# A 512-step recurrence: keys spread by bf16 matmuls, queries by a broadcasting DMA, one of two state sums on GpSimd

**Profile.** The page is one execution under the profiler, slowest core; times in us unless marked ns, Lnnn a source line. Parts: engine busy times, 40 slices in busy tenths (PEclk is TensorE's granted clock), DMA queues, the critical chain, the costliest instruction groups (busy, mean ns, idle before and its releaser), DMA issues. The chain is left out here.

```text
span 5311.3 us, 62804 instructions
## 1 busy us (share of the span) xinstructions
PE 3334.4 (63%) x13327; PEld 1777.4 (33%) x13379; DVE 2924.1 (55%) x7433; ACT 1456.3 (27%) x3018; POOL 1406.5 (26%) x2673
## 2 busy tenths in 40 slices
PE   7644445454567869995784965984784961111567
PEld 5211111111333445553343642232342531000345
DVE  1698989989646421113553234745642128999432
ACT  2433333333323411111441113642341210000121
POOL 0477777777501000000211011000101014444000
PEclk9877767677778979997897987997896985555678
DMA  2000000000012110000313112101213000000000
GB/s 80 25 0 0 0 0 0 0 0 0 8 43 84 39 37 18 18 0 23 96 51 115 58 33 82 55 21 45 83 39 115 22 29 12 0 0 0 17 17 16
DMA packets 110442, 170.44 MB, mean 32 GB/s; under 512 B 16146, under 2 KB 81171, under 8 KB 109971
## 3 DMA queue, kind: packets, MB, share of 16 engines
q1 hardware_dynamic: 89410, 131.62, 8.2%
q10 hardware_dynamic: 17874, 29.40, 1.5%
q0 software_dynamic: 3072, 8.39, 0.5%
HBM read 127.43 MB, written 40.11 MB: 32 GB/s over the span
## 5 line engine op out<-in xcount | busy, mean ns | idle before, releaser
L1236 DVE TENSOR_REDUCE sm_MX<-sm_at 128x1 f32<-128x512 f32 (+3 forms) x784 | 488.3, 655 | 225.6 <-PE sm_at L1115 132.3
L559 PE MATMUL cell_kb<-KN,cell_sel 128*128 128x512 f32 x512 | 339.8, 753 | 369.3 <-ACT cell_sel L635 369.3
L665 POOL TENSOR_TENSOR cell_SQ<-cell_S,cell_QB 128x128 f32<-128x128 f32 x1024 | 507.5, 517 | 8.6 <-ACT cell_S L648 8.5
L673 POOL TENSOR_TENSOR cell_BS<-cell_S,BT 128x128 f32<-128x128 f32 x1024 | 413.5, 407 | 324.7 <-ACT cell_S L648 295.3
L648 ACT ACTIVATE cell_S<-cell_T 128x128 f32<-128x128 f32 x1024 | 313.4, 310 | 635.4 <-DVE cell_T L608 622.3
L563 PE MATMUL cell_qb<-QR,cell_sel 128*128 128x512 f32 x512 | 331.9, 735 | 243.7 <-ACT cell_QB L630 243.7
L1218 ACT ACTIVATE sm_EX<-sm_bt 128x1024 f32<-128x1024 f32 (+2 forms) x416 | 371.9, 922 | 268.1 <-PE sm_bt L1134 197.0
L1564 PE MATMUL ex_first<-XT,ex_w 128*128 x896 | 407.7, 599 | 24.9 <-DMA ex_w<-in_e_w 14.2
L1111 PE MATMUL sm_at<-sm_KS,sm_QS 96*128 96x512 bf16 (+3 forms) x1024 | 304.5, 348 | 128.2 <-DMA sm_KS<-split_k 99.1
L608 DVE TENSOR_TENSOR cell_T<-cell_BS,cell_T 128x128 f32<-128x128 f32 x1024 | 376.6, 409 | 0.2 <-issue 0.2
L863 POOL TENSOR_TENSOR hd_parts<-hd_R,hd_parts 128x512 bf16<-128x512 f32 x64 | 74.2, 1159 | 1097.4 <-ACT hd_parts L889 1097.4
(11 more groups left out here) (343 smaller groups left out, 5783.5 us busy)
## 6 DMA issues: line engine op xcount, KB each, us to landing
sp_w<-in_e_w ACTq DMA_DIRECT2D x28, 1024.0 KB, 8.9
split_q<-hd_parts SPq DMA_DIRECT2D x96, 128.0 KB
split_k<-hd_parts SPq DMA_DIRECT2D x96, 128.0 KB
sm_QS<-split_q SPq DMA_DIRECT2D x64, 192.0 KB
sm_KS<-split_k SPq DMA_DIRECT2D x64, 192.0 KB
ex_w<-in_e_w SPq DMA_DIRECT2D x12, 768.0 KB, 6.8
tok_xg<-in_xk SPq DMA_DIRECT2D x4, 2048.0 KB, 9.5
sm_QS<-split_q SPq DMA_DIRECT2D x64, 128.0 KB
```

The costliest lines, as they stand in the source:

```text
L559: pe.matmul(kb[pp % 4][:], sel[:], KN[:, 2 * pp:2 * pp + 2, :], start=True, stop=True).then_inc(kb_ready, 1)
L665: pool.tensor_tensor(SQ[:, t, c, :], S[t % 2][:, c, :], QB[(t // 2) % 2][:, t % 2, c, :], ALU.mult).then_inc(sq_done, 1)
L673: pool.tensor_tensor(h4(BS[:, c, :]), h4(S[(t + 1) % 2][:, c, :]), BT[:, c * CH:(c + 1) * CH, ds(TL * i + t, 1)].to_broadcast([P, CH, HD]) ...
L1236: dve.tensor_reduce(MX[hg % 2][:, qt, heads[0]:heads[-1] + 1], at[(NA * hg + i) % 2][:, 0:len(heads) * n] .rearrange("p (h k) -> p h k", k=n),
```

**Timings so far.**

| what | value |
|---|---|
| time, median of 3 runs | 5315.17 us (5311.64 to 5316.34) |
| span of the profiled execution | 5311.3 us |
| TensorE clock granted, mean of the span | 0.797 |
| first to last matmul of the input stage | 87.0 to 173.7 us |
| recurrence, first to last output reduction | 180.7 to 1409.6 us |
| VectorE, mean of one: L589, L597, L601, L608, L578 | 281, 282, 279, 409, 406 ns |
| GpSimd, mean of one: L673, L665 | 407, 517 ns |
| ScalarE, mean of one: L648 | 310 ns |

**Task.**

```python
S0 = jnp.zeros((b, h, n, n), x.dtype)              # b=4, h=8, n=32
def step(S, inp):
    k, v, q, beta = inp
    kn = k / (jnp.linalg.norm(k, axis=-1, keepdims=True) + 1e-06)
    retrieved = jnp.einsum('bhij,bhj->bhi', S, kn)
    delta = v - retrieved
    S = jnp.tanh(beta[..., None] * S + delta[..., None] * kn[..., None, :])
    Sq = jnp.einsum('bhij,bhj->bhi', S, q)
    out = Sq * jax.nn.silu(Sq)
    return (S, out)
S_final, outs = jax.lax.scan(step, S0, (k_all, v_all, q_all, beta_all))   # 512 steps
```

**Modification.** In the input stage the keys are normalized tile by tile in natural row order, split into three bf16 parts whose sum is the fp32 key, and written to DRAM, as are the queries. In the recurrence, one fixed selector of 12 rows (3 parts x 4 batches) spreads and adds the three parts in one bf16 matmul; queries come by a DMA that broadcasts each batch's rows to 32 partitions, a block of 16 steps at a time, double buffered. The second chain's outer product goes to PSUM; the first chain's stays in SBUF, and its sum moves from VectorE to GpSimd. The values `v` are placed half a block at a time and ahead.

```diff
@@ stage_cell_inputs
+                for n, (q, b) in enumerate(tiles):
+                    rows = slice(q * P, (q + 1) * P)
+                    sp.wait_ge(q_copied, n + 1)
+                    sp.dma_start(queries_d[b, rows, :], QS[n % NB][:]).then_inc(q_stored[n % NB], 16)
+                    sp.wait_ge(low_ready, n + 1)
+                    sp.dma_start(keys_d[:, b, rows, :].rearrange("c t d -> t c d"), PK[n % NB][:]) \
+                        .then_inc(k_stored[n % NB], 16)
...
+                for n in range(NT + 2):
+                    if n < NT:
+                        act.wait_ge(kq_mm, n + 1)
+                        if n >= NB:
+                            act.wait_ge(ss_ready, n - NB + 1)
+                        act.activation(sq[n % NB][:], bank[2 + n % NB][:, 0:D], ACT.Square).then_inc(sq_ready, 1)
...
+                        act.activation(QS[n % NB][:], bank[2 + n % NB][:, D:2 * D], ACT.Copy).then_inc(q_copied, 1)
+                        roots(n)
+                    if 1 <= n <= NT:
+                        high(n - 1)
+                    if n >= 2:
+                        mid(n - 2)
@@ stage_cell
-        T2 = s.sb("T2", [P, NCH, CW])
+        T2 = [s.sb(f"T2{c}", [P, CW]) if c in POOL_SUMS else s.ps(f"T2{c}", [P, 512]) for c in range(NCH)]
...
+                def load(i, f, again):
+                    if again:
+                        sp.wait_ge(kb_ready, NP2 * (i - 1))
+                    sp.dma_start(KP[f][:].rearrange("p t d -> p (t d)"),
+                                 keys_d[:, :, ds(TL * i, TL), :].rearrange("c b t d -> (c b) (t d)")) \
+                        .then_inc(kp_loaded[f], 16)
+                    if again:
+                        sp.wait_ge(sq_done, 8 + 2 * TL * (i - 1))
+                    for b in range(B):
+                        sp.dma_start(QB[f][Q4 * b:Q4 * b + Q4, :, :, :].rearrange("p t c w -> p (t c w)"),
+                                     queries_d[b, ds(TL * i, TL), :].rearrange("t d -> (t d)").unsqueeze(0)
+                                     .to_broadcast([Q4, TL * D])).then_inc(qb_loaded[f], 16)
...
-                        pe.matmul(kb[pp % 4][:], sel[:], KN[:, 2 * pp:2 * pp + 2, :],
-                                  start=True, stop=True).then_inc(kb_ready, 1)
-
-                        pe.wait_ge(qb_copied, 2 * (NP * i + pp) + 2)
-                        pe.matmul(qb[pp % 2][:], sel[:], QR[:, 2 * pp:2 * pp + 2, :],
-                                  start=True, stop=True).then_inc(qb_ready, 1)
+                            pe.matmul(kb[pp % 4][:], sel[:], KP[f][:, 2 * pp:2 * pp + 2, :],
+                                      start=True, stop=True).then_inc(kb_ready, 1)
...
                     def summed(t, c):
+                        if c in POOL_SUMS:
+                            return
                         dve.wait_ge(outer_done, count(i, t, c) + 16)
 
                         dve.wait_ge(bs_ready, count(i, t, c))
-                        dve.tensor_tensor(T3[:, c, :], BS[:, c, :], T2[:, c, :], ALU.subtract) \
-                            .then_inc(sum_done, 1)
+                        dve.tensor_tensor(T3[:, c, :], BS[:, c, :], T2[c][:, 0:CW], ALU.subtract) \
+                            .then_inc(sum_done[c], 1)
...
+                        def kept(t, c):
                             pool.wait_ge(state_ready, count(i, t, c))
-
-                            pool.wait_ge(outer_done, count(i, t, c) + 14)
                             pool.tensor_tensor(h4(BS[:, c, :]), h4(S[(t + 1) % 2][:, c, :]),
                                                BT[:, c * CH:(c + 1) * CH, ds(TL * i + t, 1)].to_broadcast([P, CH, HD]),
                                                ALU.mult).then_inc(bs_ready, 1)
+
+                        def summed(t, c):
+                            pool.wait_ge(outer_done, count(i, t, c) + 16)
+                            pool.wait_ge(bs_ready, count(i, t, c))
+                            pool.tensor_tensor(T3[:, c, :], BS[:, c, :], T2[c][:, 0:CW], ALU.subtract) \
+                                .then_inc(sum_done[c], 1)
+
+                        for t in range(TL):
+                            for c in range(NCH):
+                                kept(t, c)
+                            if t:
+                                query(t - 1, 0)
+                            for c in POOL_SUMS:
+                                summed(t, c)
+                            if t:
+                                query(t - 1, 1)
+POOL_SUMS = (0,)
```

More of the change, by code:

```diff
@@ L345, with stage_cell_inputs @@
 TH = T // TL
-def stage_cell_inputs(nc, XT, KN, QR, V, BT, w_in, w_kq, w_vb, b_beta):
+def stage_cell_inputs(nc, XT, keys_d, queries_d, V, BT, w_in, w_kq, w_vb, b_beta):
+    NB = 4
     with ExitStack() as stack:
@@ L356, in stage_cell_inputs @@
         wvb = s.sb("wvb", [P, HN, KC, 2 * HD])
-        wh = [s.sb(f"wh{i}", [P, KC, 2 * HD]) for i in range(2)]
         bb = s.sb("bb", [P, HN])
[L359 to L362, removed]
+        sq = [s.sb(f"sq{i}", [P, D]) for i in range(NB)]
+        QS = [s.sb(f"QS{i}", [P, D]) for i in range(NB)]
+        KS = [s.sb(f"KS{i}", [P, D]) for i in range(NB)]
+        R = [s.sb(f"R{i}", [P, D]) for i in range(NB)]
+        PK = [s.sb(f"PK{i}", [P, KEY_PARTS, D], BF16) for i in range(NB)]
+        ss = [s.sb(f"ss{i}", [P, HN]) for i in range(NB)]
+        nrm = [s.sb(f"nrm{i}", [P, HN]) for i in range(NB)]
+        inv = [s.sb(f"inv{i}", [P, HN]) for i in range(NB)]
         bank = [s.ps(f"bank{i}", [P, 512]) for i in range(8)]
@@ L366, in stage_cell_inputs @@
         xp_ready = s.sem("xp_ready")
-        xs_ready = s.sem("xs_ready")
         kq_mm = s.sem("kq_mm")
-        k_copied = s.sem("k_copied")
         q_copied = s.sem("q_copied")
@@ L373, in stage_cell_inputs @@
         nrm_ready = s.sem("nrm_ready")
-        inv = s.sem("inv")
-        wh_ready = s.sem("wh_ready")
+        inv_step = s.sem("inv_step")
+        keys_ready = s.sem("keys_ready")
+        high_ready = s.sem("high_ready")
+        rest_ready = s.sem("rest_ready")
+        mid_ready = s.sem("mid_ready")
+        low_ready = s.sem("low_ready")
+        q_stored = [s.sem(f"q_stored{i}") for i in range(NB)]
+        k_stored = [s.sem(f"k_stored{i}") for i in range(NB)]
+        tail_cleared = s.sem("tail_cleared")
         vb_mm = s.sem("vb_mm")
         vb_copied = s.sem("vb_copied")
+        tiles = [(q, b) for q in range(TB) for b in range(B)]
         with nc.Block() as block:
@@ L384, in _ @@
                 sp.dma_start(bb[:], b_beta).then_inc(loaded, 16)
+                for n, (q, b) in enumerate(tiles):
[5 more added lines that the diff above has]
+                        .then_inc(k_stored[n % NB], 16)
+                for i in range(NB):
+                    sp.wait_ge(q_stored[i], 16 * NT // NB)
+                    sp.wait_ge(k_stored[i], 16 * NT // NB)
             @block.tensor
@@ L388, in _ @@
                 pe.wait_ge(loaded, 64)
-                with pe.Fori(0, B) as b:
+                for b in range(B):
                     for e in range(KC):
-                        pe.wait_ge(xp_ready, KC * b + e + 1)
+                        if b:
+                            pe.wait_ge(xp_ready, KC * (b - 1) + e + 1)
                         for k in range(KC):
-                            mm = pe.matmul(bank[e][:], wi[:, k, e * P:(e + 1) * P], XT[:, k, ds(b * T, T)],
+                            mm = pe.matmul(bank[e][:], wi[:, k, e * P:(e + 1) * P], XT[:, k, b * T:(b + 1) * T],
@@ L395, in _ @@
                                            start=(k == 0), stop=(k == KC - 1))
                         mm.then_inc(xp_mm, 1)
[L397 to L418, removed]
+                for n, (q, b) in enumerate(tiles):
+                    pe.wait_ge(xp_ready, KC * b + KC)
+                    if n >= NB:
+                        pe.wait_ge(q_copied, n - NB + 1)
+                        pe.wait_ge(keys_ready, n - NB + 1)
+                    for k in range(KC):
+                        mm = pe.matmul(bank[2 + n % NB][:], XP[:, k, b * T + q * P:b * T + (q + 1) * P], wkq[:, k, :],
+                                       start=(k == 0), stop=(k == KC - 1))
+                    mm.then_inc(kq_mm, 1)
@@ new lines, in _ @@
+                for h in range(HN):
+                    for ty in range(2):
+                        n = 2 * h + ty
+                        if n >= 4:
+                            pe.wait_ge(vb_copied, n - 4 + 1)
+                        if n < 4:
+                            pe.wait_ge(keys_ready, NT - NB + n + 1)
+                            pe.wait_ge(q_copied, NT - NB + n + 1)
+                        for b in range(B):
+                            for k in range(KC):
+                                mm = pe.matmul(bank[2 + n % 4][Q4 * b:Q4 * b + Q4, :],
+                                               wvb[:, h, k, ty * HD:(ty + 1) * HD], XP[:, k, b * T:(b + 1) * T],
```

(226 more changed lines are left out.)

**Outcome.** Slower: a run takes 1.2% more time than it did.

| what | before | after |
|---|---|---|
| median | 5315.76 us | 5375.65 us (5374.5 to 5378.05) |
| ratio, 95% interval | 1 | 1.0115 (1.0101 to 1.013) |
| span of the profiled execution | 5311.3 us | 5376.3 us |
| first to last output reduction (recurrence) | 180.7 to 1409.6: 1228.9 us | 175.9 to 1478.1: 1302.2 us |

The change made the kernel 1.15% slower. Of the 65.0 us between the two profiled spans, the recurrence gives +73.3, the start of it -4.8 (175.9 for 180.7) and everything behind it -3.5.

A forecast was written before the change was run, and what follows sets the result against it. GpSimd was to replace VectorE as the recurrence's limit: 1178 us of steps plus some 10 of turns, 47 us less than 1235; with the input stage about 52 less in all, giving 5262 us, range 5185 to 5325.

The forecast's parts named there:

- some 10 us of loop turns: Recurrence: allowance for loop turns, some 10 us in all, added to 1178 us of steps.
- The steady step: Recurrence: one step set by GpSimd's chain of products, query, sum, Tanh and handoffs, about 2.3 us, 1178 us in all.
- the two handoffs: Recurrence step: passing between ScalarE and GpSimd, taken as 0.2 and 0.1 us.
- the removed wait for keys: Recurrence: VectorE's 109.3 us wait, mostly for a new key selector in each 16-step block, would go.
- VectorE's five kinds of work: Recurrence: with one of two sums taken away, VectorE's work shrinks to roughly 1.9 us a step.
- the contention: Recurrence: some of GpSimd's time is contention with VectorE's sum; query pair 0.87 us where VectorE idles, otherwise 1.01.
- the 5 us that were forecast: Input stage: pipelined key tiles save an estimated 10 us, keys' round trip through memory gives about 5 back.
- The strongest counter-case: Recurrence: GpSimd operations stay 0.5 us, handoffs 0.25 or more; step 2.45 us, time about 5340 us; slower overall 0.14.

**Why the prediction was wrong.**

The prediction was 5262 us, faster; the kernel took 5375.65 us, slower.

**The main cause of the slowdown is GpSimd's loop turn.** The double-buffered queries made GpSimd's loop body two blocks long, 32 steps and 160 vector operations, where it had 16 steps and 64 (374 instructions for 169). At each of its 15 turns GpSimd stands still for 10.7 us, 160.4 us in all, and the recurrence waits; before, 31 turns cost 4.9 us in all. With the blocks cut to 8 steps, so that the body holds 16 steps again (198 instructions), the standstills vanished and the kernel took 5218.68 us, 157 us less than the changed kernel and 1.8% less than before. The Trainium skill, "Runtime: NRT & Kernel Launch", section "Instruction fetch mechanics", says that a taken branch to code outside the engine's small instruction window has to fetch it before execution goes on; the trace agrees, with the instruction packets of the whole program rising from 47 to 126 in the long body and back to 50 in the short one, and with none from 220 to 1300 us before the change, 68 after it and 2 with the short body. How large that window is, the runs do not settle.

**The broadcast made more than half of a turn's price.** The 2.1 MB of queries for a later block are issued when a block's last queries are done, which in every second block is the very moment of the turn. With the broadcast issued 8 steps later the standstill fell from 10.7 to 4.2 us and the time to 5277.81 us. At the border inside the body, where a broadcast starts but no turn is made, GpSimd goes on without a pause, so the broadcast does not hold up GpSimd by itself. A turn of the long body costs 4.2 us, and meeting the broadcast adds 6.5 us.

**The step that failed** was the term "some 10 us of loop turns", which no row of the profile before stood behind: it measured 160.4 us, and it alone turns a gain into a loss. With 150 us more, the forecast of 5262 would have read about 5412, too high by 36 us. That is about what two smaller errors leave: the steps were forecast 56 us too long in all, and about 20 us of longer block ends and late first queries were left out.

**The steady step** was forecast at about 2.3 us, limited by GpSimd. The limit was right: VectorE waits in nearly every step (478 of 512), and the loop of two state products, a query, the sum, the Tanh and the two handoffs adds up to 2.19 us. The size was off by 0.11 us, 56 us in 512 steps. The operations are shorter from start to start than taken (0.73, 0.41 and 0.45 us for 0.8, 0.46 and 0.46), while the handoffs, 0.18 us to GpSimd and 0.11 us to ScalarE for 0.2 and 0.1, were taken well. The forecast's own terms add up to 2.33 us, not 2.3, which is 15 us in 512 steps.

**Moving the sum was itself a loss, and the prediction did not weigh leaving it.** The prediction saw that the move would make the step longer, about 2.3 us for 2.20, and set the removed wait for keys against that. It put VectorE's five kinds of work at roughly 1.9 us, but only with one sum gone. With both sums put back on VectorE and both outer products in PSUM, the step was 1.93 us and the kernel took 5247.37 us, 128 us less than with the sum on GpSimd. In that run VectorE's sum took 281 ns on average (275 to 290), 409 (279 to 555) before the change, and GpSimd's query product beside it 454 ns, 517 before. The trace before shows where the sum was slow. Both of its inputs lie in SBUF there, and the pair of sums in a step takes 0.75 us beside GpSimd's query products, but 0.48 us in the first step of a block, where GpSimd does nothing (from 254.65 to 258.80 us):

```profile
257.22 0.48 DVE L608 TENSOR_TENSOR cell_T<-cell_BS,cell_T 128x128 f32<-128x128 f32 x2
...
803.90 0.75 DVE L608 TENSOR_TENSOR cell_T<-cell_BS,cell_T 128x128 f32<-128x128 f32 x2
```

VectorE's other two products, which read the keys from PSUM, take 281 and 279 ns on average there, though GpSimd works beside nearly all of them. The Trainium skill, "Advanced Engine Details and Errata", section "GPSIMD Details", says that GpSimd shares a read and a write interface with VectorE and conflicts with VectorE instructions that have two SBUF inputs; these numbers agree, since the sum had two such inputs before and one after. So the prediction had seen the contention, but as a cost of GpSimd's alone: VectorE's step became shorter without the move, and the move put a longer chain in its place. This is a loss against what the change could have brought, not against before, since 2.19 us equals the old step.

**What was right:** VectorE's wait for keys spread by a new selector in each block, 93.8 of the 109.3 us that it waited there before, is gone (3.4 us once). The input stage with its reload of keys gained the 5 us that were forecast (first output reduction at 175.9 for 180.7), but GpSimd then waits 6.4 us for the first queries, so on balance nothing was gained there. The two parts of that term, 10 us saved and 5 us lost, were not measured one by one. The strongest counter-case named in the prediction, slow GpSimd operations and slow handoffs, did not happen: the loss came from elsewhere. Its step of 2.45 us was not the sum of its terms either: two products at 0.8, a query and a sum at 0.5 each, the Tanh at 0.31 and two handoffs at 0.25 us make 2.61 us, which would have meant a time of about 5420 us and not 5340.

What stays open: at which length of the body the standstills begin, and whether it is the length or the place of the code that counts. GpSimd's bodies of 169 and 198 instructions turned without a standstill, those of 296 and 374 had one at each turn; VectorE's loop, with 272 instructions in the run with both sums back, shows no wait at the turns where GpSimd goes on. No run of its own shows that the place in PSUM alone eased the two engines: the trace before argues for it, but the queries' way to GpSimd and the matmuls were changed along with it.

**What to carry to other kernels.**

When double buffering is written as two blocks in one loop body, count the body on every engine: a loop that ran without pause can begin to load its code at each turn, and the profile shows that as idle time with the releaser "issue" once per turn, with more packets in the instruction queue. Place large transfers away from such turns, or halve the block so that the body keeps its old length. Before an operation is handed to another engine, look for what makes it slow where it is; here the sum left on VectorE, with its outer product in PSUM, gave a step of 1.93 us, and the sum moved to GpSimd 2.19 us.

**What the runs showed that was not expected.**

A transfer of data slows the loading of code: the same turn cost 10.7 us with a 2.1 MB broadcast in flight and 4.2 us without. And a body of 296 instructions in GpSimd's loop already pays at every turn, while one of 198 does not. The size of the gain on both sides was not expected either: in the run with both outer products in PSUM, an fp32 sum of 128 x 128 on VectorE took 281 ns, 409 before, and GpSimd's product beside it 454 ns, 517 before. The mean of 409 ns hid two cases, a pair of sums at 0.48 us with GpSimd idle and at 0.75 us with GpSimd at work.
